# The work ahead of batch 0 in another order on each engine, and twelve multiplications of zeros on TensorE

### What does this kernel compute?

```python
def reference(...):        # x: 8 x 3 x 96 x 96, x_txt: 8 x 128; width 256, 16 heads, 4 experts of width 1024
    h_img = concat(cls, patches(x) @ W.T + b) + pos                 # 8 x 37 x 256
    e = token_W[x_txt] + type_W[types] + pos_W                      # 8 x 128 x 256
    h_txt = layernorm(e) * ln_w + ln_b
    h = concat([h_img, h_txt], axis=1)                              # 8 x 165 x 256
    n = layernorm(h)
    Q, K, V = n @ Wq.T + bq, n @ Wk.T + bk, n @ Wv.T + bv
    Q, K = rope(Q), rope(K)
    h = h + softmax(causal(Q @ K.T / 4)) @ V @ Wo.T + bo
    n = layernorm(h)
    e = argmax(n @ Wg + bg)                                         # one expert for each row
    return h + gelu(n @ W1[e] + b1[e]) @ W2[e] + b2[e]
```

### Which lines change?

The order of the loads changes: the rows of the layer norm come ahead of the patches, the small weights are loaded in two parts (query and key, then value and output), and the constants get semaphores of their own. Each batch's token rows get a semaphore. GpSimd's clearing of buffers moves to VectorE. On VectorE the type and position rows are summed before the token rows come, and the second text half moves behind the image work, its second normalisation between the maxima of batches 0 and 1; GpSimd's addition of `ln_b` moves to VectorE, and its additions of `bo` move into and ahead of the batch loop. ScalarE splits the small weights in two parts and scales the keys of batch 1 alone; VectorE scales those of batch 0. TensorE transposes the first text half ahead of the images, runs three groups of four multiplications of zeros (128x128 by 128x512, f32), and takes both projections, then maxima, then values. The diff, cut to its core:

```diff
+            sp.dma_start(rb[:, RB["ln_w"]:RB["bo"]], rows_b[RB["ln_w"]:RB["bo"]].partition_broadcast(P)).then_inc(ld_ln, 16)
             for k in range(KP // 2):
                 if k == 1:
 
-                    sp.wait_ge(te_in[0], 16 * TG)
+                    for b in range(TG):
+                        sp.wait_ge(te_in[b], 16)
                 sp.dma_start(xp[:, 2 * k:2 * k + 2, :], patches[:, 2 * k:2 * k + 2, :]).then_inc(ld_x[k], 16)
                 sp.dma_start(wp[:, 2 * k:2 * k + 2, :], w_patch[:, 2 * k:2 * k + 2, :]).then_inc(ld_x[k], 16)
-            sp.dma_start(rb[:, RB["ln_w"]:RB["wg"]], rows_b[RB["ln_w"]:RB["wg"]].partition_broadcast(P)).then_inc(ld_ln, 16)
+            sp.dma_start(wsm[:, QK_COLS], w_small[:, QK_COLS]).then_inc(ld_qk, 16)
+            sp.dma_start(col[:, :], cols).then_inc(ld_qk, 16)
             sp.dma_start(base1[:, :], base_pos).then_inc(ld_pos, 16)
             sp.dma_start(base2[:, :], base_add).then_inc(ld_pos, 16)
-            sp.dma_start(wsm, w_small).then_inc(ld_small, 16)
-            sp.dma_start(col[:, :], cols).then_inc(ld_small, 16)
             sp.dma_start(cf[:, :], c_f32).then_inc(ld_c, 16)
-            sp.dma_start(cb[:, :].bitcast(mybir.dt.uint16), c_bits).then_inc(ld_small, 16)
-            sp.dma_start(rb[:, RB["wg"]:ROWS], rows_b[RB["wg"]:ROWS].partition_broadcast(P)).then_inc(ld_rows, 16)
+            sp.dma_start(wsm[:, VO_COLS], w_small[:, VO_COLS]).then_inc(ld_vo, 16)
+            sp.dma_start(cb[:, :].bitcast(mybir.dt.uint16), c_bits).then_inc(ld_cb, 16)
+            sp.dma_start(rb[:, RB["bo"]:ROWS], rows_b[RB["bo"]:ROWS].partition_broadcast(P)).then_inc(ld_rows, 16)
...
+            def embedding(b):
                 pool.indirect_dma_start(h_txt[:, b, :], None, tok_tab,
-                                        bass.IndirectOffsetOnAxis(ids_sb[:, b:b + 1], 0)).then_inc(te_in[b // TG], 16)
-            pool.memset(neghalf[:, :], -0.5)
-            for i in range(2):
-                pool.memset(vv[i][:, :, :], 0.0)
-                pool.memset(vv2[i][:, :, :], 0.0)
...
-            pool.wait_ge(pool_c, 1)
+            def w_small_low(c, split):
+
+                pool.wait_ge(wsplit_a, split)
+                pool.tensor_tensor(wsl[:, c], wsm[:, c], wsh[:, c], ALU.subtract).then_inc(wsplit_p, 1)
+
+            for b in range(B - 1):
+                embedding(b)
+            pool.wait_ge(cleared, 1)
             inverse_std_txt(0, 0)
-            inverse_std_txt(0, 1)
-            bias_txt(0)
-
+            embedding(B - 1)
+            inverse_std_txt(1, 0)
+            w_small_low(QK_COLS, 2)
             pool.wait_ge(img, 3 * IT + 2)
             pool.tensor_tensor(rstd[:, 0:IT], veps[:, 0:IT], neghalf[:, 0:IT], ALU.pow).then_inc(img_rs, 1)
-            def w_small_low(c):
-
-                pool.wait_ge(wsplit_a, 2)
-                pool.tensor_tensor(wsl[:, c], wsm[:, c], wsh[:, c], ALU.subtract).then_inc(wsplit_p, 1)
-
-            inverse_std_txt(1, 0)
-            w_small_low(slice(0, K2 * 4 * P))
-            bias_txt(1)
-            w_small_low(slice(K2 * 4 * P, W_SMALL))
+            inverse_std_txt(0, 1)
+            w_small_low(VO_COLS, 5)
             inverse_std_txt(1, 1)
...
-            act.activation(wsm, wsm, ACT.Copy, scale=WS).then_inc(wsplit_a, 1)
-            normalise_txt(0, 1)
-            act.wait_ge(wsplit_a, 1)
...
                 act.activation(xT[:, 0, :, IPB * i:IPB * i + n, 0:IMG],
                                bank[i][:, 0:K2 * m].rearrange("p (k b n) -> p k b n", k=K2, b=n), ACT.Copy)\
                    .then_inc(xt_hi, 1)
+
+            def w_small_high(c, n):
+
+                act.activation(wsm[:, c], wsm[:, c], ACT.Copy, scale=WS).then_inc(wsplit_a, 1)
+                act.wait_ge(wsplit_a, n + 1)
+                act.activation(wsh[:, c], wsm[:, c], ACT.Copy).then_inc(wsplit_a, 1)
+
+            normalise_txt(0, 0)
+            act.wait_ge(ld_qk, 32)
+            w_small_high(QK_COLS, 0)
+            act.activation(bqk64[:, :], col[:, 0:4], ACT.Copy, scale=WS).then_inc(wsplit_a, 1)
+            normalise_txt(1, 0)
             transposed_txt(0)
-            normalise_txt(1, 1)
+            for i in range(IT):
+                images_high(i)
+            act.wait_ge(ld_vo, 16)
+            w_small_high(VO_COLS, 3)
+            normalise_txt(0, 1)
 
             def keys_by_head(b):
...
             act.wait_ge(ld_c, 16)
-            keys_by_head(0)
+            keys_by_head(1)
             v_rows(0)
-            keys_by_head(1)
-            transposed_txt(1)
             w_split(*w_halves[0])
             maxima_high(0)
+            normalise_txt(1, 1)
+            transposed_txt(1)
             for t in range(B):
                 batch(t)
...
 
-                dve.wait_ge(te_in[g], 16 * TG)
                 for k in range(TG):
                     b = TG * g + k
-                    v.scalar_tensor_tensor(h_txt[:, b, :], typd[:, :], types_f[:, b:b + 1], h_txt[:, b, :],
-                                           ALU.mult, ALU.add).then_inc(txt_a.sem, 1)
-                dve.wait_ge(txt_a.sem, txt_a.at(g, f"e{TG - 1}"))
-                h = group(h_txt[:, :, :], g)
-                v.tensor_tensor(h, h, over_tiles(ptype[:, :]), ALU.add).then_inc(txt_a.sem, 1)
+                    dve.wait_ge(prep, 4 + b)
+                    dve.wait_ge(te_in[b], 16)
+                    v.tensor_tensor(h_txt[:, b, :], h_txt[:, b, :], x1t[g][:, k, :], ALU.add).then_inc(txt_a.sem, 1)
+                    dve.wait_ge(txt_a.sem, txt_a.at(g, f"e{k}"))
+                    v.bn_stats(st_txt[:, 0, b, :], h_txt[:, b, :]).then_inc(txt_a.sem, 1)
+                statistics_txt(0, g)
+
+            def weigh_txt(g):
+
+                for half in range(2):
+                    h = h_txt[:, TG * g + 2 * half:TG * g + 2 * half + 2, :]
+                    dve.wait_ge(txt_n[0].sem, txt_n[0].at(g, f"n{2 * half + 1}"))
+                    v.tensor_tensor(h, h, over_two(row("ln_w")), ALU.mult).then_inc(txt_b.sem, 1)
+                    dve.wait_ge(txt_b.sem, txt_b.at(g, f"w{half}"))
+                    v.tensor_tensor(h, h, over_two(row("ln_b")), ALU.add).then_inc(txt_b.sem, 1)
+                for k in range(TG):
+                    dve.wait_ge(txt_b.sem, txt_b.at(g, f"b{k // 2}"))
+                    v.bn_stats(st_txt[:, 1, TG * g + k, :], h_txt[:, TG * g + k, :]).then_inc(txt_b.sem, 1)
+                statistics_txt(1, g)
 
             def offset_txt(u, g):
 
                 dve.wait_ge(txt_rs[u].sem, txt_rs[u].at(g))
                 v.scalar_tensor_tensor(group(off_txt[:, u, :], g), group(mv_txt[:, u, :, 0], g), -1.0,
                                        group(rs_txt[:, u, :], g), ALU.mult, ALU.mult).then_inc(txt_off[u].sem, 1)
-
-            def weigh_txt(g):
-                dve.wait_ge(ld_ln, 16)
-                dve.wait_ge(txt_n[0].sem, txt_n[0].at(g))
-                h = group(h_txt[:, :, :], g)
-                v.tensor_tensor(h, h, over_tiles(row("ln_w")), ALU.mult).then_inc(txt_w.sem, 1)
...
+            v.memset(zero[:, :], 0.0)
+            v.memset(first_tile[:, :], 0.0)
+            v.memset(logit[:, :, :], 0.0)
...
             dve.wait_ge(ld_txt, 48)
             v.tensor_copy(types_f[:, :], types_i[:, :]).then_inc(prep, 1)
             v.tensor_tensor(typd[:, :], row("type1"), row("type0"), ALU.subtract).then_inc(prep, 1)
...
+            for b in range(TG):
+                place_txt(b)
             embed_txt(0)
-            statistics_txt(0, 0)
-            embed_txt(1)
+            for b in range(TG, B):
+                place_txt(b)
             offset_txt(0, 0)
-            statistics_txt(0, 1)
-
             dve.wait_ge(ld_pos, 32)
             v.tensor_tensor(base1[0:IPB * IMG, :], base1[0:IPB * IMG, :], base2[0:IPB * IMG, :], ALU.add).then_inc(img, 1)
+            dve.wait_ge(ld_ln, 16)
             weigh_txt(0)
-            offset_txt(0, 1)
             dve.wait_ge(img, 1)
-            dve.wait_ge(pool_c, 1)
+            dve.wait_ge(cleared, 1)
+            dve.wait_ge(emb_ps, 1)
             for i in range(IT):
                 n, m = img_rows(i)
-                dve.wait_ge(emb_ps, 1)
                 v.tensor_tensor(h_img[0:m, i, :], bank[i][0:m, 0:D], base1[0:m, :], ALU.add).then_inc(img, 1)
+            offset_txt(1, 0)
             for i in range(IT):
                 n, m = img_rows(i)
                 dve.wait_ge(img, i + 2)
@@ -763,23 +782,19 @@
                 v.bn_aggr(mv[0:m, i, :], st6[0:m, i, :]).then_inc(img, 1)
             dve.wait_ge(img, 3 * IT + 1)
             v.tensor_scalar(veps[:, 0:IT], mv[:, :, 1], EPS, None, ALU.add).then_inc(img, 1)
-            statistics_txt(1, 0)
-            weigh_txt(1)
-            offset_txt(1, 0)
             dve.wait_ge(img_rs, 1)
             for i in range(IT):
                 n, m = img_rows(i)
                 v.tensor_scalar(x1[0:m, i, :], h_img[0:m, i, :], mv[0:m, i, 0:1], rstd[0:m, i:i + 1],
```

(168 more changed lines are left out.)

9 lines of the change are left out of this document (5 added, 4 removed).

### What did one profiled run look like?

The page is one execution under the profiler, slowest core; times in us unless marked ns, Lnnn a source line. Parts: engine busy times, 40 slices in busy tenths (PEclk is TensorE's granted clock), DMA queues, the critical chain, the costliest instruction groups (busy, mean ns, idle before and its releaser), DMA issues.

```text
span 312.2 us, 10259 instructions
## 1 busy us (share of the span) xinstructions
PE 229.4 (73%) x3897; PEld 181.2 (58%) x3897; DVE 201.4 (64%) x492; ACT 139.2 (45%) x294; POOL 107.4 (34%) x118
## 2 busy tenths in 40 slices
PE   0940056768898999999979953105999999999992
PEld 0620054546676676767656742004988888888881
DVE  1739885555648787878784889863565565645641
ACT  1008424345858586867675682000533424233340
POOL 5825826320415150606060543122033222332112
PEclk9995555899999999999999995555899999999998
DMA  5798000000030314131314111103112211122000
GB/s 167 221 373 338 0 0 2 0 3 2 13 128 14 126 18 157 24 150 21 153 24 183 39 31 63 53 23 84 33 52 61 85 52 49 52 72 75 19 9 1
DMA packets 7577, 23.20 MB, mean 74 GB/s; under 512 B 1788, under 2 KB 2302, under 8 KB 6256
## 3 DMA queue, kind: packets, MB, share of 16 engines
q1 hardware_dynamic: 5360, 16.52, 15.2%
q0 software_dynamic: 2176, 6.07, 6.4%
HBM read 18.53 MB, written 4.54 MB: 74 GB/s over the span
## 4 chain that ended last, share of the span: by engine, by line
PE 55%; DVE 29%; issue 5%; DMA 5%; POOL 3%; ACT 2%; POOLq 0%; DVEq 0%; SPq 0%
PE banks L1373 6%; DVE mx_b L805 6%; PE banks L1387 5%; PE banks L1375 4%; PE banks L1374 4%; DVE x L833 4%; PE banks L1143 4%; PE banks L1126 4%; PE banks L1389 4%; PE banks L1388 4%; PE banks L1262 4%; PE banks L1199 4%; DVE junk L871 3%; DMA h_txt<-tok_tab,ids_sb 3%; POOL h_txt L398 2%
## 5 line engine op out<-in xcount | busy, mean ns | idle before, releaser
L666 ACT ACTIVATE junk<-banks,col 128x128 f32<-128x128 f32 x112 | 32.0, 368 | 82.6 <-PE banks L1375 82.6
L1373 PE MATMUL banks<-probs,wh 128*128 128x128 f16 x224 | 47.5, 226 | 1.3 <-DVE probs L1022 1.2
L1375 PE MATMUL banks<-probs,wl 128*128 128x128 f16 x224 | 47.2, 225 | 0.0
L1374 PE MATMUL banks<-probs,wh 128*128 128x128 f16 x224 | 47.2, 225 | 0.0
L479 POOL TENSOR_TENSOR wl<-shared,wh 128x1024 f16<-128x1024 f32 x16 | 33.9, 2142 | 34.3 <-ACT wh L626 34.3
L509 POOL DMA_INDIRECT shared<-tokrows,from_rows x14 | 13.7, 976 | 62.9 <-DVE shared L1029 51.1
L1387 PE MATMUL banks<-wh,probs 128*128 x112 | 30.7, 274 | 0.7 <-DVE probs L1038 0.3
L1389 PE MATMUL banks<-wl,probs 128*128 x112 | 30.5, 272 | 0.0
L1388 PE MATMUL banks<-wh,probs 128*128 x112 | 30.5, 272 | 0.0
L805 DVE TENSOR_REDUCE mx_b<-banks 128x8 f32<-128x512 f32 (+2 forms) x24 | 26.7, 1141 | 4.6 <-PE banks L1153 4.6
L1373 PEld LDWEIGHTS banks<-probs,wh 128*128 x224 | 22.5, 100 | 7.9 <-issue 3.3
(11 more groups left out here) (171 smaller groups left out, 583.3 us busy)
## 6 DMA issues: line engine op xcount, KB each, us to landing
shared<-w_exp SPq DMA_DIRECT2D x8, 1024.0 KB, 5.3
tokrows<-rows SPq DMA_DIRECT2D x8, 256.0 KB, 3.8
rb<-rows_b SPq DMA_DIRECT2D x1, 1026.0 KB, 10.7
shared<-w_small SPq DMA_DIRECT2D x1, 1024.0 KB, 8.3
shared<-patches SPq DMA_DIRECT2D x3, 296.0 KB, 3.9
shared<-w_patch SPq DMA_DIRECT2D x3, 256.0 KB, 4.5
tokrows<-rows SPq DMA_DIRECT2D x8, 64.0 KB
rb<-rows_b SPq DMA_DIRECT2D x1, 384.0 KB, 7.9
```

The lines of the kernel that those rows point to most:

```text
L666: act.activation(gf[:, n, :], hidden[par][n // 4][:, (n % 4) * P:(n % 4 + 1) * P], ACT.Gelu, bias=col[:, bass.ds(e * KF + (6 + n), 1)], sc ...
L1373: mm(o, wh[k][:, bass.ds(at, P)], xs[par][:, 0, k, :], start=k == 0, stop=False)
L1374: mm(o, wh[k][:, bass.ds(at, P)], xs[par][:, 1, k, :], start=False, stop=False)
L1375: last = mm(o, wl[k][:, bass.ds(at, P)], xs[par][:, 0, k, :], start=False, stop=k == K2 - 1)
```

### How fast was the old version?

| what | us |
|---|---|
| median of 3 runs (lowest, highest) | 315.13 (313.14, 318.59) |
| the profiled execution's own time | 314.35 |
| its span in the trace | 312.2 |
| TensorE, VectorE, ScalarE, GpSimd busy | 229.4, 201.4, 139.2, 107.4 |
| first half of the token rows: first VectorE work on it | starts 9.69 |
| last matrix multiplication of the patch embedding | starts 16.84, group takes 2.84 |
| image tiles on VectorE, bias added (L755, 3 of 111x256) | 1.08 |
| text bias of the second half on GpSimd (L432) | starts 36.58, takes 2.35 |

### What was predicted before the run?

Until batch 0's scores at 75.39 us, waits handed between engines bound the kernel. Rotation 9 us earlier, about 4 saved, about 3 given back: 10 to 11 us gained, kept by the batches, giving 304.5 us, range 299.5 to 310.5.

### Faster or slower?

New time over old: 1.0079, so slower.

The changed kernel takes 316.54 us (median of 20 runs, 314.91 to 318.50), the kernel before 315.53 us in runs beside it. The ratio is 1.0079 with a 95% interval of 1.0058 to 1.0099: 0.8% slower. The profiled execution took 317.21 us, its span in the trace is 315.3 us.

What follows compares the result with a forecast made beforehand.

Steps and rivals of the forecast that it cites:

- from the first rotation to the scores: Stretch up to batch 0's scores: 25 us before, about 4 saved by clock and values' projection, about 3 given back.
- The 3 us that were to be given back: Before batch 0's scores: the second half's weighing, now between the maxima, and its later transposes cost about 3 us.
- the price of the values' projection: Ahead of the scores: values moved out of the way, 24 multiplications at 2.89 us, within about 4 saved with the clock.
- The first rotation: forecast near 41: After the second half's embedding (some 3.5 us) and a wait for GpSimd, batch 0's rotation comes 9 us earlier.
- the projection's start: First projection: possible near 33 us after transposes and splits, about 36 to 37 with the zeros, against 45.36 before.
- their net cost: Twelve multiplications of zeros in the path before the first projection: 3 to 4 us net.
- The normalising of the images: On VectorE: three multiplications that took 4.97 us no longer run beside GpSimd's 2.35 us bias; images normalised near 30 or 31.
- The last step: Behind batch 0's scores: TensorE's batches keep the 10 to 11 us gained at the start.
- The rival that was named: Zeros at half clock in the path, second half's work filling VectorE between maxima: only 3 us remain, 312 us; no separate chance.

### Why was the prediction wrong?

**The main cause.** The change did take the second text half out of the path of the first projection: the first rotation came 5.2 us earlier (45.16 instead of 50.36) and the first maxima 8.5 us earlier. All of it was given back ahead of batch 0's scores, which start at 75.67 us instead of 75.39, by things that the same change puts into the path: multiplications of zeros, a block of VectorE work between the maxima, in which TensorE's clock falls, and GpSimd tensor operations beside VectorE's small operations. Without the zeros alone the scores came 3.1 us earlier (the kernel took 313.83 us); with the block cut to 16 of 256 columns 2.8 us (313.96 us); with GpSimd's tensor operations moved behind 3.7 us (313.61 us). With all three edits they came 10.8 us earlier, and the kernel took 304.53 us, 0.965 of the kernel before (0.958 to 0.972). This shows that these three took what the start had gained. It does not bear the forecast out: that this is the predicted 304.5 us is luck, since the forecast had the zeros and the block in its sum, at 3 to 4 and about 3 us, and without them would have been near 298 us. And 2.8 us of the gain are work that the kernel needs somewhere.

**The step that failed: from the first rotation to the scores.** This stretch took 25 us before; the forecast took off 4 (a clock that is up, the values' projection out of the way), put 3 back (the second half's weighing and its transposes) and had about 24. It measured 30.5 us. Up to the first maxima 3.3 of the 4 us were saved. The 3 us that were to be given back are the term that was wrong: behind the first maxima the changed kernel loses 8.8 us against the kernel before.

- From the first to the last maxima of batch 0, 3.2 us. This is the weighing, which holds VectorE from 52.3 to 56.8 us while TensorE is idle for 4.83 us; its size was about right.
- From there to the first maxima of batch 1, 1.3 us. This is GpSimd, which was in the forecast only where its bias goes away. Its first split of expert weights and its addition of `bo` now stand beside VectorE's product of 128x96 (1.82 us instead of 0.26) and its offset (2.31 instead of 0.16). With them moved behind, this stretch took 4.2 us, as before the change (4.1).
- From there to the last maxima of batch 1, 4.3 us. Here the projection of batch 2 now stands ahead of the last maxima on TensorE, and it runs at half clock: the clock, counted as up, was up at 50 to 54 us, fell in the idle time, and the projection took 3.50 us. The kernel before, at full clock, needed about 1.9 and hid it beside VectorE's maxima. With the gap filled by more zeros the clock stayed up and the stretch took 5.14 instead of 7.40 us, so 2.3 us are the clock's; but those zeros took 8.78 us, and the kernel 317.11. Shortening the gap was not enough: with the weighing cut to 16 columns TensorE was idle for 1.83 us, the clock fell all the same, and the projection took 3.50 us.

The order of TensorE's work is not the cause by itself. Putting the last maxima of batch 1 back ahead of the projection of batch 2 moved the scores by 0.6 us and gave 315.41 us, because the projection at half clock then stood behind the maxima. That order together with a clock held up was not tried.

The row from which the forecast took the price of the values' projection (54.61, 24 multiplications, 2.89 us) is the query and key projection of batch 1, which stays ahead of the first maxima. The values' 12 multiplications stand just ahead of it in the chain of waits of the kernel before, with nearly the same time, so that the sum is not hurt:

```profile
51.77 2.83 PE banks L1143 x12
```

**The first rotation: forecast near 41, measured 45.16.** Two offsets of 128x4 on VectorE account for most of the 4.2 us; one of them is shown by a run, the other only argued. The first stands right ahead of the rotation and took 2.07 us instead of 0.16, beside GpSimd's split of the value and output weights; with that split moved behind it the rotation came at 43.16. VectorE's wait for GpSimd was in the forecast, this blocking was not, though the trace before already had such an offset at 2.30 us beside a GpSimd tensor operation. The second stands ahead of the image statistics, at 26.56, and took 2.08 us beside GpSimd's split of the query and key weights. It lies in the chain of waits too, and its 1.9 us too much fit the projection's start at 34.8 us without the zeros, where the forecast had 33.

**The zeros were mis-sized, and their net cost came out right by luck.** The forecast sized four multiplications of 512 columns at 1.9 us at full clock and 3.8 at half, from a row of twelve records that took 2.84 us. But each f32 multiplication leaves two records: the patch embedding has 18 multiplications in the program and 36 in the trace. The row was six multiplications, and four of zeros took 3.70 us at full clock, twice what was reckoned. The second group ran mostly at half clock, took 5.29 us in the path, and held the transposes of the images, ready at 32.06, until 36.62. The third put the projection off to 40.6 us, where 36 to 37 was forecast, but the projection was done at 42.5 and the rotation waited for VectorE and GpSimd until 45.16. So the zeros cost 3.6 us at the rotation, inside the 3 to 4 that were allowed.

**What held.** The normalising of the images was to come out from beside GpSimd's bias, and took 1.05 us instead of 4.97. The last step, that the batches keep a gain, held in part: with the three edits the scores were 10.5 us earlier than before the change and the time 9.4 us lower (304.53 against 313.97 beside it), but its profiled execution, the slowest of the four, was only 7.2 us shorter in the trace (305.0 against 312.2). The rival that was named, the second half filling VectorE between the maxima with the zeros at half clock, had half of the mechanism, without GpSimd and without the clock that falls behind it; it was priced at 312 us.

**What is open.** In the changed kernel's profile TensorE was granted half clock in 165 to 170 us, where the kernel before had full clock with the same work, and batch 7's scores came 3.3 us late instead of 0.3. Without those 3.0 us its span of 315.3 would be about 312, as before the change, by this estimate. TensorE is partly idle ahead of that place in both (2.68 us busy in 160 to 165 us). All six variants show such a fall. The three edits, each alone, are 2.6 to 3.4 us ahead of the kernel before at batch 0's scores and 0.1 to 0.7 us at batch 6's, which fits times about level with it. What decides whether the clock falls there was not tried. Nor was a wait early in the path: VectorE stands idle for 5.82 us until 20.49 for a table that is added for the images (`base_add`), and the first half's weighing stands behind that addition in its program.

On the blocking: the Trainium skill, "SBUF — State Buffer", section "Who interferes with whom", says that a VectorE instruction with two SBUF inputs contends with a GpSimd instruction that reads SBUF, and that one with at most one SBUF input does not, outside the 2-port modes. The traces agree: with GpSimd's tensor operations moved behind, beside the same one of them, a rotation step that reads PSUM and one tensor of SBUF took 0.39 us as it does alone, and the subtraction of two SBUF tensors 1.23 instead of 0.50 us. The images' normalising reads one tensor of SBUF and took 4.97 us beside GpSimd before the change; whether it ran in such a mode, no trace here shows. On the clock: "TensorE: Matmul & The Clock Gate" of the Trainium skill, section "What's actually happening", has the throttled state as the default that activity releases. Here the granted clock was 1.00 at 52 to 54 us, 0.50 at 56 to 58 us, while TensorE did nothing, and still 0.50 at 66 to 68 us with TensorE fully busy.

### What carries over to other kernels?

Work that leaves one chain lands in another: before counting a block as hidden, write down the engine and the microseconds it gets in its new place and who waits there; here 4.4 us of VectorE between two matrix stages cost nearly 3 us, and TensorE's clock fell in the gap. Count multiplications in the program and not records in a row before sizing a filler, and put filler only where the next real instruction is later than the filler's end. Look at what GpSimd reads beside each short VectorE operation with two SBUF inputs: an operation of 0.16 us became 2.3 us.

### What did the runs show that had not been expected?

An f32 multiplication of 128x128 by 128x512 takes 0.88 to 0.93 us at full clock (ten in 8.78 us, four in 3.70 us) and shows as two records. And holding the clock early gave back 0.6 us at most of the 3.6 that it cost at the first rotation: ahead of the first maxima of batch 0 TensorE's clock had been granted at 1.00 from 36 to 44 us, and it was at 0.50 in 46 to 48 us, after TensorE had waited from 42.5 to 45.9 us for the first rotation on VectorE.
